# Four heads in one exponential on narrow diagonal steps, five steps held, and a written-out order of the work

**Profile.** The page is one execution under the profiler, slowest core; times in us unless marked ns, Lnnn a source line. Parts: engine busy times, 40 slices in busy tenths (PEclk is TensorE's granted clock), DMA queues, the critical chain, the costliest instruction groups (busy, mean ns, idle before and its releaser), DMA issues.

```text
span 889.9 us, 19042 instructions
## 1 busy us (share of the span) xinstructions
PE 844.8 (95%) x6460; PEld 291.6 (33%) x6460; DVE 747.1 (84%) x2379; ACT 720.6 (81%) x1169; POOL 295.7 (33%) x568
## 2 busy tenths in 40 slices
PE   9898999999999999999999999999999999999997
PEld 6433423332222332324233433342223323222221
DVE  5898778999999989887945889999998999999920
ACT  1148677868998788888979887889998788999996
POOL 3225404633104415046355445632113424110110
PEclk9899689999999999999999999999999999999999
DMA  6110000110000000100010002000001000000000
GB/s 189 49 43 19 2 2 5 57 43 20 1 2 2 1 1 1 43 18 3 1 53 9 2 2 61 3 1 26 1 1 39 25 25 3 24 3 1 2 1 24
DMA packets 20256, 18.03 MB, mean 20 GB/s; under 512 B 4144, under 2 KB 20160, under 8 KB 20160
## 3 DMA queue, kind: packets, MB, share of 16 engines
q1 hardware_dynamic: 19072, 15.74, 5.8%
q10 hardware_dynamic: 1088, 1.07, 0.4%
HBM read 10.24 MB, written 6.29 MB: 19 GB/s over the span
## 4 chain that ended last, share of the span: by engine, by line
PE 59%; DVE 18%; issue 9%; ACT 9%; POOL 5%; DMA 0%; POOLq 0%; SPq 0%; ACTq 0%; DVEq 0%
PE ps L1758 20%; PE ps L1724 12%; PE ps L1746 11%; DVE ps L1448 7%; DVE mxp L1445 5%; ACT probs L1229 5%; PE ps L1642 3%; ACT relu L1217 2%; PE ps L1690 2%; DVE mxp L1448 2%; PE ps L1657 2%; PE ps L1647 2%; PE ps L1565 1%; POOL u L937 1%; POOL u_x L986 1%
## 5 line engine op out<-in xcount | busy, mean ns | idle before, releaser
L1229 ACT ACTIVATE probs<-ps 128x1024 f32<-128x1024 f32 (+5 forms) x802 | 554.9, 767 | 81.2 <-PE ps L1746 76.3
L1758 PE MATMUL ps<-probs,v_l 128*32 128x512 f32 (+3 forms) x2560 | 301.9, 549 | 2.9 <-DVE mxp L1445 0.6
L1448 DVE CUSTOM_DVE_ANT_0 ps<-ps,mask 128x384 f32<-128x384 f32 (+3 forms) x512 | 234.2, 524 | 28.7 <-PE ps L1724 26.7
L1746 PE MATMUL ps<-q_t,k_tl 50*128 50x512 f16 (+3 forms) x1280 | 240.0, 356 | 14.4 <-ACT probs L1229 3.9
L1445 DVE TENSOR_REDUCE mxp<-ps 128x1 f32<-128x512 f32 x384 | 240.2, 683 | 12.7 <-PE ps L1724 10.1
L1724 PE MATMUL ps<-k_tl,q_t 48*128 48x512 f16 (+3 forms) x1152 | 239.4, 340 | 6.9 <-ACT k_tl L1127 1.9
L971 POOL TENSOR_SCALAR_AFFINE_SELECT probs<-probs 128x256 f32<-128x256 f32 x256 | 102.1, 411 | 396.4 <-ACT probs L1229 394.6
L1448 DVE CUSTOM_DVE_ANT_0 ps<-ps,relu 128x256 f32<-128x256 f32 (+1 forms) x256 | 136.1, 586 | 16.3 <-PE ps L1724 15.4
L1724 PEld LDWEIGHTS ps<-k_tl,q_t 48*128 48x128 f16 x1152 | 74.8, 95 | 158.9 <-DVE mxp L1445 48.1
L1746 PEld LDWEIGHTS ps<-q_t,k_tl 50*128 50x128 f16 x1280 | 65.6, 94 | 182.3 <-ACT probs L1229 85.3
L1217 ACT ACTIVATE relu<-ps 128x512 f32<-128x512 f32 x192 | 106.8, 621 | 5.7 <-PE ps L1724 5.2
(11 more groups left out here) (182 smaller groups left out, 633.2 us busy)
## 6 DMA issues: line engine op xcount, KB each, us to landing
q_t<-q_scratch SPq DMA_DIRECT2D x96, 64.0 KB, 2.2
q_scratch<-q_part SPq DMA_DIRECT2D x16, 256.0 KB, 2.2
out_dram<-x_sb SPq DMA_DIRECT2D x4, 512.0 KB, 2.9
x_sb<-in_L_attn_x_dram SPq DMA_DIRECT2D x3, 512.0 KB, 5.1
q_t<-m_row SPq DMA_DIRECT2D x64, 4.0 KB
wqkv_n<-in_L_ffn_W_qkv_dram ACTq DMA_DIRECT2D x1, 768.0 KB, 5.5
w_in_sb<-in_L_attn_W_in_dram SPq DMA_DIRECT2D x1, 384.0 KB, 5.5
x_sb<-in_L_attn_x_dram ACTq DMA_DIRECT2D x1, 256.0 KB, 3.5
```

Source lines behind the costliest of these rows:

```text
L1229: last = a_.activation(out if len(banks) == 1 else out[:, n:n + 1, :], bank[:, :, P * i:QW], ACT.Exp, scale=SCALE / LIFT ** 2)
L1448: last = v_.tensor_tensor_reduce(scores, scores, added, 1.0, LOWEST, ALU.add, ALU.max, accum_out=to)
L1746: last = mm(ps[:, BANK[e][n], P * i:QW], k_cols(ROWS_XM, hh, l, kt, P), q_rows(ROWS_XM, c, g, hh, P * i, QW - P * i), start=True, stop=True)
L1758: last = mm(out_bank[VW * hh:VW * hh + VW, P * i:QW], v_l[:, l, kt, :], probs[:, s % NB, hh, P * i:QW], start=j == 0, stop=j == key_tiles( ...
```

**Starting point.**

| what | before |
|---|---|
| time, median of 3 | 886.76 us (886.3 to 890.58) |
| span of the profiled execution | 889.9 us |
| PE busy | 844.8 us, 95% |
| DVE busy | 747.1 us, 84% |
| ACT busy | 720.6 us, 81% |
| POOL busy | 295.7 us, 33% |
| chain that ended last | PE 59%, DVE 18%, issue 9%, ACT 9%, POOL 5% |

**Task.**

```python
def _L0_ffn_ref(x, W_gate, W_qkv):                 # 16 heads of 16, x is 1 x 2048 x 256
    gating = jax.nn.softmax(x @ W_gate.T, axis=-1)
    idx = jnp.argmax(gating, axis=-1)
    indicator = jax.nn.one_hot(idx, H, dtype=gating.dtype)
    gating_top1 = indicator * jnp.max(gating, axis=-1, keepdims=True)
    q, k, v = jnp.split(x @ W_qkv.T, 3, axis=-1)
    k_shared = jnp.einsum('bth,bthd->btd', indicator, k.reshape(Bb, Tt, H, hd))
    v_shared = jnp.einsum('bth,bthd->btd', gating_top1, v.reshape(Bb, Tt, H, hd))
    q = q.reshape(Bb, Tt, H, hd).transpose(0, 2, 1, 3)
    att = jnp.einsum('bhqd,bkd->bhqk', q, k_shared) * (1.0 / math.sqrt(hd))
    att = jnp.where(causal[None, None, :, :], att, -jnp.inf)
    att = jax.nn.softmax(att, axis=-1)
    return jnp.einsum('bhqk,bkd->bhqd', att, v_shared).transpose(0, 2, 1, 3).reshape(Bb, Tt, C)

x = L0_attn_x
x = x + 0.5 * _L0_ffn_ref(_layernorm(x), L0_ffn_W_gate, L0_ffn_W_qkv)
x = x + _L0_attn_ref(_layernorm(x), ...)           # a gated linear recurrence over t, with its projections
x = x + 0.5 * _L0_ffn_ref(_layernorm(x), L0_ffn_W_gate, L0_ffn_W_qkv)
```

**Modification.** On steps at most 256 queries wide (two of the four diagonal steps of a unit, 64 in the kernel) the four heads' scores go into one pair of banks, two heads side by side in each, and one exponential and one mask treat all four; before, it was two of each. The buffer `probs` holds five steps instead of four. The model's search is gone: ORDER is read from strings of digits, one per piece (0 scores, 1 sums, 2 maxima, 3 ends, 4 rows, 5 side work), and a letter is a filler of one (a), two (b) or three (c) matmuls. The 22 strings hold 16 a, one b and one c. The side work loses its step numbers and keeps its order; the pieces ahead of the woven part are unchanged. In the model the cost of a change of TensorE's mode goes from 110 to 97 ns, and a "row" counts as another form of matmul; the model now only hands out banks.

```diff
-NB = 4
-LAG = 3
+NB = 5
...
-PER_STEP = 2
+NARROW = QW // 2
...
-SIDE_WORK = [(-7, 8, prepare(0, 1)), (18, 19, [("bias",)]), (19, 20, [("size",)] + SPLIT), (23, 28, prepare(0, 2)),
...
+SIDE = prepare(0, 1) + [("bias",), ("size",)] + SPLIT + prepare(0, 2) + prepare(0, 3) + branch(0) + prepare(1, 0) \
+    + branch(1) + prepare(1, 1) + branch(2) + prepare(1, 2) + branch(3) + prepare(1, 3)
...
-TURN_MODE, ROW_TRIP, QUERY_TRIP = 110, 2300, 6000
+TURN_MODE, ROW_TRIP, QUERY_TRIP = 97, 2300, 6000
...
-SAME_MODE, MAXIMA_FIRST, LOOK = 400, 500, 300
-AHEAD, LOSS = 12, (("PE", 1.0), ("DVE", 1.0), ("ACT", 1.0))
...
+def per_step(s):
+
+    return 1 if width(s) <= NARROW else 2
...
+PICKS = (
+    "52222222525222522252455522522205002250220155221402225522055022052120114220523221001022522005111220142352201222",
...
+    "01022142022221222011002022322220102222022222122020112201202201202201022201020221022021022021020221220021220220",
+    "014011100030b0a100a010011100a010100a100a010010a010010a0100011a11c33",
+)
...
-    scores = [("qk", s, hp) for s in range(len(STEPS)) for hp in range(2)]
+    scores = [("qk", s, hp) for s in range(len(STEPS)) for hp in range(per_step(s))]
...
-    while any(at[k] < len(lists[k]) for k in range(len(lists))):
-        found = candidates()
-        fill = filler(found)
-        if fill:
-            order.append(("warm", warm) + fill)
-            clock.place(order[-1])
-            warm += 1
-            continue
-        k = found[0][2]
-        if found[0][1] > -1e7 and len(found) > 1 and AHEAD:
-            k = min((outlook(f[2]), n, f[2]) for n, f in enumerate(found))[2]
-        order.append(take(k))
+    lists = [iter(work) for work in (scores, sums, maxima, ends, rows, SIDE)]
+    for pick in "".join(PICKS):
+        if pick.isalpha():
+            order.append(("warm", warm, ord(pick) - ord("a") + 1, min(clock.free) <= clock.at["PE"]))
+            warm += 1
+        else:
+            order.append(next(lists[int(pick)]))
+        clock.place(order[-1])
...
                     if j < TC:
                         pool.wait_ge(s_exp, exp_no(s, k))
-                        pr = probs[:, s % NB, 2 * k:2 * k + 2, P * j:P * j + P]
+                        n = GH // per_step(s)
+                        pr = probs[:, s % NB, n * k:n * k + n, P * j:P * j + P]
                         g_.affine_select(out=pr, in_=pr, compare_op=ALU.is_ge, fill=0.0, base=0,
-                                         pattern=[[0, 2], [1, P]], channel_multiplier=-1).then_inc(s_msk, 1)
+                                         pattern=[[0, n], [1, P]], channel_multiplier=-1).then_inc(s_msk, 1)
...
-                    out = probs[:, s % NB, 2 * k:2 * k + 2, P * i:QW]
-                    banks = scores_of(s, k)
-                    for n, bank in enumerate(banks):
-                        last = a_.activation(out if len(banks) == 1 else out[:, n:n + 1, :], bank[:, :, P * i:QW],
-                                             ACT.Exp, scale=SCALE / LIFT ** 2)
+                    w = width(s)
+                    n = GH // per_step(s) // 2
+                    out = probs[:, s % NB, 2 * n * k:2 * n * k + 2 * n, P * i:QW].rearrange("p (x o) q -> p o x q", o=2)
+                    done = 0
+                    for both in scores_of(s, k):
+                        scores = ps[:, both, QW - n * w:QW].rearrange("p o (x q) -> p o x q", x=n)
+                        banks = both.stop - both.start
+                        last = a_.activation(out[:, done:done + banks], scores, ACT.Exp, scale=SCALE / LIFT ** 2)
+                        done += banks
...
-                    for n in range(2):
-                        hh = 2 * e[2] + n
-                        last = mm(ps[:, BANK[e][n], P * i:QW], k_cols(ROWS_XM, hh, l, kt, P),
+                    heads, w = GH // per_step(s), width(s)
+                    for n in range(heads):
+                        hh, col = heads * e[2] + n, QW - (heads // 2 - n // 2) * w
+                        last = mm(ps[:, BANK[e][n % 2], col:col + w], k_cols(ROWS_XM, hh, l, kt, P),
                                   q_rows(ROWS_XM, c, g, hh, P * i, QW - P * i), start=True, stop=True)
                     last.then_inc(s_qk, 1)
```

More of the change, by code:

```diff
@@ L3 @@
 from contextlib import ExitStack
+from itertools import accumulate
 T = 2048
@@ L202, in width @@
     return QW - P * key_tile(UNITS[u][1], j)[1]
+def per_step(s):
+    return 1 if width(s) <= NARROW else 2
 def weights(e, past):
     if e[0] == "qk":
-        mask = [("POOL", 460)] if STEPS[e[1]][1] < TC else []
-        return 0.44 * width(e[1]), "rows", [("ACT", EXP + EXP_COLUMN * width(e[1]) * 2)] + mask
+        heads = GH // per_step(e[1])
+        mask = [("POOL", 230 * heads)] if STEPS[e[1]][1] < TC else []
+        return 0.22 * heads * width(e[1]), "rows", [("ACT", EXP + EXP_COLUMN * width(e[1]) * heads)] + mask
     if e[0] == "pv":
@@ L229, in weights @@
     pe, then = WEIGHT[e[0]]
-    return pe, "full", then
+    return pe, "columns" if e[0] == "row" else "full", then
 def unit_no(l, c, g):
@@ L271, in __init__ @@
         self.mode = self.past = None
-        self.summing = False
         self.stretch, self.streamed, self.full = FIRST_W - 1.0, 0.0, True
[L274 to L294, removed]
     def run(self, t, work):
@@ L342, in ready @@
             u, j = STEPS[e[1]]
-            if ("qk", e[1], 1) not in ended:
+            scores = ("qk", e[1], per_step(e[1]) - 1)
+            if scores not in ended:
                 return None
-            t = max(t, ended["qk", e[1], 1] + TO_PE)
+            t = max(t, ended[scores] + TO_PE)
             return max(t, min(self.free)) if j == 0 else t
@@ L416, in place @@
             self.mode, self.past = form, e
-            self.done["PE"] += pe if e[0] != "warm" else 0
         reach = TO_READER if pe else 0
@@ L432, in place @@
                     self.free[b] = t + TO_PE
-            self.done[engine] += took
             reach = TO_NEXT
-        if e[0] in ("pv", "oev"):
-            self.summing = e[0] == "pv" and e[1] not in LAST
         if e[0] == "oev":
@@ L441, in place @@
         ended[e] = t
-        self.said.append(e)
+PICKS = (
+    "52222222525222522252455522522205002250220155221402225522055022052120114220523221001022522005111220142352201222",
+    "02222111220222202302221022012252222111222423220022022202222102222201220102220120140220510022102112250202300512",
+    "0a2222252515555255252001010012201020122222112224553222052222505522205555022201222255552250051020221050a0a41115",
+    "05522250102225211220253222221022022222a02210220522102225022221515502250a22012222205201421122222530220555522220",
+    "25055220222221220021520202120221520220120220102220102220102220142222021222022122022221122022203202010202202102",
+    "20122102201022201202220102220140220102222212222221220222a22011220203022012220012201202012201500505521220102220",
+    "10202214025222221022225022212202221122222255502202302201202201220110205221202252202212205022051220052202212220",
+    "52204122220522201022012222115222205302205102022221202051011020210522250102022105220212205202252221002210202210",
+    "22201222050224120022122220211222225055225222350500522122222555220012201222210502021020552210220212502201220522",
+    "02215002215500212201502201205252014022201222555522112222302222552222552252022225522050220550220150220210221102",
+    "20212022015002055110222010202210222010002251554110005055550001110055500555555301001011500115050222102055550102",
+    "22225102222122202222212205555221022222555202222a42202221202225202225502221022255020214200221102225252522222032",
+    "21020122222501100012502102255010022211422222522235222205222205552522055022505555222505100101154010155500225150",
+    "20221102222532225221255222252202210520220122222011022522205002210222051022052222011220534022221222222122012225",
+    "02205150220120220512202010222011022023310220120202211202201022014222220222122222012222200222012200210222010220",
+    "211220023201022022012201410202210222212022221222202222a2202012022010202210220210202211220203202201020105051515",
+    "14220021202201220022102220142205522221005022205155422055550220110222222555500103550420122012201512220012502201",
+    "22202014022222102201222220102222211202023302222120221020220122011200223201220102211122022030201222010220121122",
+    "02201032222411112222202033002201022222012222102201222220210220210220212022012022012022010222012200210222012200",
+    "21222200124222222112222220302000220222222022120222012201021220122020120220120220122020120220122020120220122220",
+    "01022142022221222011002022322220102222022222122020112201202201202201022201020221022021022021020221220021220220",
+    "014011100030b0a100a010011100a010100a100a010010a010010a0100011a11c33",
+)
@@ L583 @@
 DIAGONAL = [j < TC for _, j in STEPS]
-DIAGONAL_BEFORE = [sum(DIAGONAL[:s]) for s in range(len(STEPS))]
+EXPS = list(accumulate(per_step(s) for s in range(len(STEPS))))
```

(11 more changed lines are left out.)

1 line of the change is left out of this document (removed).

**Predicted.** TensorE was taken to bound the kernel, 844.8 of 890 us busy. Savings of 2.5 us (fused exponentials), 6 us (order) and 2 us (clock), about 10.5 us in all, gave 876 us, range 864 to 886.

**Effect.** Faster: a run takes 3.9% less time than it did.

The changed kernel takes 854.27 us (852.79 to 858.87, 4 runs) beside 888.67 us (886.3 to 890.71) for the kernel before in the same comparison: a ratio of 0.961, 95% interval 0.9571 to 0.9649, about 34 us less. The forecast was 876 us, 864 to 886: right in direction, and the gain three times as large.

What follows compares the result with a forecast made beforehand.

Steps and rivals of the forecast that it cites:

- TensorE bounds the kernel, with another engine close in each stretch: Whole kernel: TensorE busy 844.8 of 890 us, ScalarE 720.6 and VectorE 747.1 us, so something else is close in every stretch.
- The last 40 us: End of the kernel: the only stretch that looks bound by ScalarE, busy 32.2 us there while VectorE is idle.
- The order is worth what its fillers stood for, at most 16 us, counted as 6: Woven part: at least 49 of 128 fillers go, each an idle gap of 336 ns; some gaps return as plain waits.
- The fused exponentials save about 12 us of ScalarE, of which 2.5 count: Narrow steps, 128 and 256 wide: one exponential for two saves about 0.18 us each; 2 to 3 us counted.
- TensorE's useful matmuls stay the same: On TensorE: useful matmuls keep number and size; only waits, fillers and the slow-clock stretch from 60 to 150 us can shrink.
- The fifth buffer: Between scores and sums: it lets scores run ahead where a sum is late; no size of its own.
- The clock gives back 2 us: From 60 to 150 us, granted clock 0.87, about 12 us of full speed lost: better filling may give back 2 us.
- The way to a slower kernel: an order that fits the model and not the chip: Some hundred score-sum changes wait 0.1 us more, narrow steps hold banks: 10 to 15 us beyond savings, 893 us; slower 0.08.

**Why the prediction was wrong in size.**

The kernel got faster by 34 us (854.27 us, ratio 0.961), mainly because its order of work is better: with nothing changed but the order, found by a search of mine that carries 400 unfinished orders along instead of one, the kernel before fell from 891.5 to 868.4 us (ratio 0.9745), two thirds of the gain. The forecast was 876 us, from 6 us for the order, 2.5 us for the fused exponentials and 2 us for the clock.

- **TensorE bounds the kernel, with another engine close in each stretch.** Right, but the conclusion from it was too small. VectorE's busy time stayed (747.1 and 745.4 us) and its idle time fell by 37 us; its waits for maxima from TensorE fell from 42.1 to 22.8 us and ScalarE's for scores from 76.3 to 49.3 us. A busy share of 95% for TensorE before and after said nothing about room: fillers, matmuls that don't overlap and half-speed matmuls all count as busy. The last 40 us, read as bound by ScalarE (32.2 us busy), had TensorE busy for 33.3 us, and stayed as they were (33.0 us).
- **The order is worth what its fillers stood for, at most 16 us, counted as 6.** This term failed: the order by itself was worth 22 us. The count was right: 66 fillers went, at least 49 were forecast. But fillers mark only the gaps that the model found long enough to fill, and of the 16 us that it gave those the forecast counted 6. To see the size of the rest, take span times mean granted clock, the span as if at full clock: 867.5 us before, 845.9 us with the better searched order alone, 835.6 us with the whole change. So the order by itself is 22 of 32 us. Changes of matmul form are probably part of it (900 before, 828 after; an order found as if they were free had 985 and took 896.1 us), short waits of VectorE and ScalarE another; how much is whose is not shown. Dropping the 21 fillers that the new order still calls for made it no faster (857.5 us): fewer fillers are a sign, no cause. With the fused steps, the search that carries 400 orders along took 857.1 us and with 20 of them 895.7 us, so the gain hangs on how many are kept; 1200 gained nothing more. A better estimate was at hand: replayed in the kernels' own model of the engines' clocks, each with its own price for a change of form, the list before comes to 895.1 us and the written-out one to 849.9 us, and the reordered old steps to 865.9 us (measured 888.7, 854.3 and 868.4).
- **The fused exponentials save about 12 us of ScalarE, of which 2.5 count.** ScalarE's busy time fell by 8.2 us, since more score pieces lie in two separate banks and need two instructions (190 of 576, before 162 of 640). Under the old order, with only the steps fused, ScalarE had 7.0 us less to do and the kernel took 891.8 us, ratio 0.9995: nothing. With the order found anew by the same search the fused steps took 3 us off the full-speed span, the fifth buffer 6 us, both 10 us. But this takes lost clock off in full, and repeated executions of one kernel pay 0.65 us for each us of it; at that price the three are 6, 5 and 8 us. Such searches scatter: three orders for fused steps and five buffers gave full-speed spans of 836.3, 833.8 and 835.1 us, two for fused steps and four buffers 843.0 and 838.3, and for the old steps there is one order of each kind only. So both parts together are worth some 8 to 10 us where the order is made for them, against 2.5 counted, and their shares are not settled.
- **TensorE's useful matmuls stay the same.** In number and size, yes; but the busy time of those on narrow steps fell from 34.8 to 23.9 us, because four in a row overlap. The prediction missed that. Under the old order it brought nothing: the same fall left TensorE's busy time 2.0 us shorter and the kernel no faster.
- **The fifth buffer.** It was mentioned without a size. Giving it up in the new order, with 18 score pieces put back, cost 6.5 us (860.77 us), of which 4 to 5 us are left when lost clock is taken off.
- **The clock gives back 2 us.** Lost clock (span times one less the granted clock) fell from 21.3 to 17.1 us in the medians. Executions of one kernel show 0.65 us of span for each us lost, which makes 2.7 us. The Trainium skill, TensorE: Matmul & The Clock Gate, section Terms, puts the penalty at the throttled time times the share that the gate takes away, which is this lost clock in full; here about a third of it cost nothing. One place where it is seen: from 36 to 44 us VectorE had 7.8 us of work in 8 at a clock of 0.57 and 0.50 as well as at 1.00 and 0.77.
- **The way to a slower kernel: an order that fits the model and not the chip.** It did not happen, but the risk is real. (The forecast's sum for it does not add up either: 10 to 15 us more than is saved is 897 to 902 us, and not 893.) My search with 1200 orders kept made one that the kernel's own model prices at 848.7 us, under the 849.9 us of the new one (both from replaying the order in that model with 97 ns a change of form); it took 869.5 us, with 34.3 us of lost clock. And the new order with its narrow steps merely split again took 884.8 us.

What stays open: how the change's own search works, and why its order loses less clock than most of mine. A start shared by two orders ran at a mean clock of 0.97 in one profile and 0.91 in the other over the first 60 us, and the changed kernel's own four executions lost 13.6 to 22.3 us, so some of it is chance.

**What to carry to other kernels.**

When several engines are each over 80% busy and wait for one another, the order of issue is a variable of its own: count idle time on all of them, not fillers, and not the busy share of the first. Judge a saving on one engine only with an order found anew for it; under the old order it may vanish (here 0 us), and taken out of an order fitted to it, it may look several times as large (30 us by the time, against 3 to 6). Where the kernel carries a model that makes its order, replay the new order in it before forecasting. Compare orders over several executions, with their lost clock taken off beside the time, so that the clock's chance isn't taken for merit; take it off at the price that executions of one kernel show (0.65 here), since the full price flatters orders that lose much.

**What the runs showed of the hardware that was not expected.**

- The same instructions in the same order got a granted clock of 1.00, 0.77 and 0.81 in three stretches of 4 us from 36 to 48 us in one execution, and 0.57, 0.50 and 0.65 in another, of a kernel that differs only behind 220 us. With one kernel the span moved by 6.1 us (851.0 to 857.1) between clocks of 0.984 and 0.974.
- A low TensorE clock can show up as idle VectorE and ScalarE: 3.03 and 3.90 us of work in 6 us at 0.50. It need not: elsewhere VectorE did 3.85 us of work in 4 at 0.50. Over executions of one kernel, 1 us of lost clock went with 0.65 us of span.
- Score matmuls of four heads in a row, 256 columns each, took 13.9 us of TensorE for 128 of them; in two pairs apart they took 19.6 us. With 128 columns it was 10.0 against 15.2 us. The means of one were nearly equal (280 and 286, 224 and 226 ns); it is how far they overlap that differs, and the ends of matmuls are modelled.
